# Two-layer graph network on one core: in the dst stage, ScalarE copies the transposed h1 after the normalization instead of before it

### What does this kernel compute?

```python
edge_index = stack([src, dst])
h = maximum(layernorm(x), 0)
# layer 0
u = segment_sum(h[src], dst, N) + segment_sum(edge_attr, dst, N)
hid = relu(u @ W1 + b1)                       # 128 -> 512
o = hid @ W2 + b2 + h
x = x + layernorm(o) * gamma + beta
# layer 1
h = maximum(layernorm(x), 0)
messages = silu(concat([h[src], edge_attr]) @ mw1 + mb1)
aggregated = segment_sum(messages, dst, N)
x = x + h + silu(concat([h, aggregated]) @ uw1 + ub1) @ uw2 + ub2
```

### What does the change do?

In ticks where the newest group, or the next one, is DST (`full`), ScalarE makes the copy `transposed` after the seven normalizing activations of L989 and not before them. That concerns the 17 ticks 27 to 32 and 34, 36, ... 54, in which the group five ticks old is DENSE. In all other ticks, and on all other engines, the order stays as it was.

```diff
--- before.py
+++ after.py
@@ -978,9 +978,10 @@
                         act.wait_ge(u_done, n - 1)
                     act.copy(flat(HT[n % 2]), PS[0][:, 0:GR]).then_inc(ht_done, 1)
 
+                full = is_kind(s, DST) or is_kind(s + 1, DST)
                 if is_kind(s + 1, DST):
                     hidden(2, -1)
-                if is_kind(s - 5, DENSE):
+                if is_kind(s - 5, DENSE) and not full:
                     transposed()
 
                 if exists(s - 2):
@@ -990,6 +991,8 @@
                                              bias=nb[:, 1, u:u + 1], scale=rs[:, 1, u:u + 1])
                     ins.then_inc(n_done, 1)
 
+                if is_kind(s - 5, DENSE) and full:
+                    transposed()
 
                 if is_kind(s, SRC):
                     n = number(s)
```

### What does the profiler show before the change?

One profiled execution on the slowest core, in us unless ns is written; L12 is line 12 of the kernel. 1 busy time (PEld: TensorE's weight loads), 2 busy tenths in 40 slices (PEclk: granted clock), 3 DMA queues, 4 the chain that ended last, 5 costly groups with the idle time before them and its releaser, 6 DMA issues. The chain is left out here.

```text
span 1193.4 us, 14255 instructions
## 1 busy us (share of the span) xinstructions
PE 796.4 (67%) x3728; PEld 511.8 (43%) x3728; DVE 936.3 (78%) x2369; ACT 895.6 (75%) x2004; POOL 756.8 (63%) x808
## 2 busy tenths in 40 slices
PE   2221353444448998898999864589798778899870
PEld 1110232332225565665565552355455435556540
DVE  3689888888996766888888889999999867686410
ACT  0376877868787887889999998799999847686420
POOL 5777667678877665677777700688886000677664
PEclk9999766665568998999999996699999979999995
DMA  5456465555432223433443344767866546776741
GB/s 151 156 139 224 142 214 169 194 176 156 134 99 72 82 79 139 153 111 113 155 166 111 107 170 139 254 208 265 285 240 232 188 149 203 271 248 235 236 157 42
DMA packets 77614, 201.84 MB, mean 169 GB/s; under 512 B 20429, under 2 KB 23366, under 8 KB 77532
## 3 DMA queue, kind: packets, MB, share of 16 engines
q1 hardware_dynamic: 57596, 174.99, 42.8%
q0 software_dynamic: 19936, 25.93, 8.0%
HBM read 110.54 MB, written 96.64 MB: 174 GB/s over the span
## 5 line engine op out<-in xcount | busy, mean ns | idle before, releaser
L959 ACT ACTIVATE work<-x_in,minus_mean_rstd,rstd 128x128 f32<-128x128 f32 x588 | 234.9, 484 | 100.5 <-DVE minus_mean_rstd L1264 100.5
L894 POOL DMA_INDIRECT x_in<-in_x,gather_index x196 | 231.1, 1179 | 58.0 <-issue 57.9
L989 ACT ACTIVATE work<-work,minus_mean_rstd,rstd 128x128 f32<-128x128 f32 x588 | 235.1, 485 | 0.0
L1041 ACT ACTIVATE h<-x,minus_mean_rstd,rstd 128x128 f32<-128x128 f32 x588 | 234.7, 485 | 0.0
L1191 PE MATMUL ps<-h1T,UW 128*128 128x512 f32 x224 | 120.6, 670 | 81.1 <-ACT h1T L979 81.1
L929 POOL DMA_INDIRECT msg_h<-h_dst_scratch,gather_index x98 | 130.7, 1333 | 27.9 <-issue 27.7
L1347 DVE TENSOR_TENSOR y<-ps,x 128x896 f32<-128x896 f32 x56 | 60.6, 1083 | 109.9 <-PE ps L1146 104.1
L300 DVE BATCH_NORM_STATS2 stats<-x_in 128x6 f32<-128x256 f32 x336 | 141.1, 423 | 7.3 <-DMA x_in<-in_x,gather_index 7.3
L909 POOL DMA_INDIRECT map_value<-slot_of_node_scratch,map_index x98 | 115.3, 1176 | 31.1 <-issue 31.1
L878 POOL DMA_INDIRECT slot_of_node_scratch<-map_value,map_index x98 | 116.7, 1190 | 27.8 <-issue 27.8
L1095 PE MATMUL ps<-uT,W 128*128 128x512 f32 x224 | 104.0, 589 | 40.8 <-ACT hidden L971 40.7
(11 more groups left out here) (131 smaller groups left out, 1495.6 us busy)
## 6 DMA issues: line engine op xcount, KB each, us to landing
x_in<-in_x SPq DMA_DIRECT2D x56, 448.0 KB, 4.8
out<-y SPq DMA_DIRECT2D x56, 448.0 KB, 4.9
same_key_row<-same_key_scratch SPq DMA_DIRECT2D x22, 448.0 KB, 6.2
sumT_scratch<-sumT SPq DMA_DIRECT2D x22, 448.0 KB, 4.4
uT<-sumT_scratch SPq DMA_DIRECT2D x22, 448.0 KB, 5.0
e_in<-in_e SPq DMA_DIRECT2D x14, 448.0 KB, 5.4
eT_scratch<-hidden SPq DMA_DIRECT2D x14, 448.0 KB, 4.1
vT_scratch<-vT SPq DMA_DIRECT2D x14, 448.0 KB, 2.9
```

What stands on the lines that cost most here:

```text
L894: pool.indirect_dma_start(out=X[(s + 3) % 4][:, u, :], out_offset=None, in_=x, in_offset=bass.IndirectOffsetOnAxis(ap=IX[n % 2][:, u:u + 1 ...
L959: ins = act.activation(W[s % 4][:, u, :], X[s % 4][:, u, :], ACT.Relu, bias=nb[:, 0, u:u + 1], scale=rs[:, 0, u:u + 1])
L989: ins = act.activation(W[(s - 2) % 4][:, u, :], W[(s - 2) % 4][:, u, :], ACT.Identity, bias=nb[:, 1, u:u + 1], scale=rs[:, 1, u:u + 1])
L1041: ins = act.activation(H1[q % 2][:, u, :], Z[q % 4][:, u, :], ACT.Relu, bias=nb[:, 2, u:u + 1], scale=rs[:, 2, u:u + 1])
```

### What were the times without the change?

| | |
|---|---|
| time, median of 3 runs | 1194.67 us (1189.55 to 1196.01) |
| time of the profiled execution | 1196.01 us |
| its span | 1193.4 us |
| TensorE (PE) matmuls busy | 796.4 us, 67% |
| TensorE weight loads busy | 511.8 us, 43% |
| VectorE (DVE) busy | 936.3 us, 78% |
| ScalarE (ACT) busy | 895.6 us, 75% |
| GpSimd (POOL) busy | 756.8 us, 63% |
| mean granted clock of TensorE | 0.873 of full speed |
| ACT copy h1T, L979 | 56 of 896 ns; idle before them 63.5 us, 41.8 of it for PE L1159 |
| PE product L1191 | 224 of 670 ns; idle before them 81.1 us, for ACT L979 |

### Faster or slower?

Run time went up by 1.3%.

The changed kernel takes 1207.81 us (median of 3 runs, 1204.46 to 1214.26) against 1194.67 us before (1189.55 to 1196.01). Over all timed executions, more than these three, the ratio is 1.0126, with a 95% interval of 1.0094 to 1.0158. The change makes the kernel slower, by about 1.3% and by less than 2%. The profiled execution took 1208.35 us and its span is 1205.7 us, 12.3 us above the 1193.4 us of before.

The account below looks back on a forecast made before the run. ScalarE and TensorE passing the path through hidden activations, TensorE alone in the first six ticks, were taken as the bound. 7 us for ten pairs plus 6 us early, less 1 us overlap, made 12 us: 1207 us, between 1196 and 1215.

Parts of the forecast that it names:

- Nobody waits for the normalizing activations: In 17 ticks ScalarE's seven normalizing activations end 0.8 us earlier, which was to bring nothing.
- Chunk 1 is pushed back 0.7 us a pair: Ten pairs: TensorE's product starts near 657.3, hidden chunk 1's activation near 660.75 instead of 660.05; 7 us in all.
- In the odd ones of the early ticks 27 to 32: Copy starts near 424.8 instead of 422.08; product and aggregation wait about 2 us each, three times: 6 us.
- ScalarE's filled wait in the even early ticks: ScalarE fills its 2.36 us wait for transposes, TensorE gains nothing; rival: ScalarE limits, about 1187 us, faster at chance 0.08.
- The last dst tick only delays silu: Last dst tick: only silu is delayed and the stage behind is limited by VectorE; no cost was counted.
- 1 us off for overlap: Whole kernel: 1 us taken off the summed delays for what overlaps, leaving 12 us and 1207 us.

### Why was the prediction right in sum, and where two of its terms were wrong?

The main cause: the later copy makes TensorE start the product of L1191, which reads the copy, later, and TensorE gives out its work in order, so the product of hidden chunk 1, which stands behind it, comes later too: 7.94 us into a DST tick and not 7.24, though chunk 0, for which it waited before, is activated as early as ever. In the ten even ticks from 34 on, whose pairs (a DST tick and the DENSE tick behind it) are a closed loop of ScalarE, TensorE and VectorE, this costs 0.6 us a pair and, in two pairs, 1.7 us more. With the later copy in those ten ticks alone the kernel took 1201.79 us against 1189.74 us, ratio 1.0100 (1.0058 to 1.0142), of the 1.0126 (1.0094 to 1.0158) of the whole change. With ScalarE's order left as it was and only TensorE's product held back until the normalization is done, the nine pairs of ticks 36 to 53 took 222.3 us, 221.4 in the changed kernel and 212.6 before: the late product is enough. That kernel took 1216.58 us against 1189.74 us, more than the change itself; about half of that excess lies in ticks 28 to 33 (91.6 us against 86.4), where the held product comes later still.

Point by point:

- *Nobody waits for the normalizing activations, so making them 0.8 us earlier brings nothing.* Right. With the activations at their old place and only the product held back a pair took 24.3 us, 24.2 in the changed kernel. And with the later copy in the three even early ticks alone, where ScalarE's waits for the transposes were largest, the kernel took 1191.18 us against 1191.08 us, ratio 1.0003 (0.9977 to 1.0029).
- *Chunk 1 is pushed back 0.7 us a pair, ten times, and none is given back: 7 us.* The mechanism is right. It measured 0.6 us: the product of chunk 1 started 0.7 us later, as forecast, but took 1.67 us and not 1.77; chunk 1 was activated 9.64 us into the tick, 9.05 us before, and the pair went from 23.6 to 24.2 us. What the term left out is the clock: two of the nine pairs took 25.9 us. In them the mean granted clock was 0.89 over the long tick, the product took 2.1 to 2.2 us and that of chunk 1 3.0 us, after TensorE had stood idle for 2.6 to 2.7 us. So the nine pairs cost about 9 x 0.6 + 2 x 1.7 = 8.8 us (221.4 - 212.6 us measured) rather than 9 x 0.7 = 6.3 us. The tenth pair, ticks 34 and 35, was 1.1 us shorter than before, as its long tick had a low clock already before the change (0.67, after it 0.88).
- *In the odd ones of the early ticks 27 to 32 the product and the aggregation behind it wait about 2 us each, 6 us.* The mechanism is right and the size was about twice too large. TensorE stood idle for 1.71 us in each of ticks 29 and 31, which it had not before; tick 33 gave 0.5 us back, and ticks 28 to 33 together grew by 2.9 us (83.5 to 86.4), 2.6 us with the later copy in the early ticks alone. Tick 27 can't be judged to a microsecond, since ticks 26 and 27 come out at 24 or 27 us in kernels that do not differ there. Nor is it shown that this part makes the whole kernel slower: with the later copy in the early ticks alone, ticks 34 and 35 took 23.6 us and not 26.9, at a granted clock of 1.00 in tick 34 and not 0.67, and the kernel took 1192.81 us against 1189.74 us, ratio 1.0023 (0.9997 to 1.0050).
- *ScalarE's filled wait in the even early ticks is no gain, since TensorE is the limit.* Right but for a small rest: the 2.36 us for the transposes became 0.79 us, and 2.16 us of waiting for hidden chunk 0 followed. The later copy in the three even early ticks alone shortened ticks 28 to 33 by 0.9 us.
- *The last dst tick only delays silu, and the stage behind it, limited by VectorE, takes that up.* This step failed. Tick 54, the last DST tick, grew from 9.8 to 13.3 us, and with tick 55 the loss was 3.2 us; with the later copy in tick 54 alone it was 3.1 us. TensorE stood idle for 4.1 us before the product, was then granted half of its clock over the whole product (0.50, that is 1.2 GHz and not 2.4), and the product took 3.35 us where it had taken 1.77. So silu waited 3.45 us, and h1, with the next tick's h, stood behind silu in ScalarE's order. In tick 55 VectorE, busy for 10.8 of the 10.9 us of that tick before the change and so its limit, had to wait 3.00 us for the product behind silu before it could add up y, where it had not waited before; that is why it could not take the delay up. Ticks 56 to 61 took 67.6 us with the later copy in tick 54 alone and 67.2 us before, so the 3.1 us were not given back there. An estimate of the share of the clock: 3.35 - 1.77 = 1.6 us of silu's wait; the other 1.9 us would have been there at the full clock too. The time of that kernel, 1193.05 us against 1189.74 us, ratio 1.0026 (0.9999 to 1.0052), fits this and does not show it by itself.
- *1 us off for overlap, 12 us in all, 1207 us.* Measured 1207.81 us. That the sum came out so close is luck in part. The ten pairs gave 7.7 us (8.7 in nine, -1.1 in the tenth) where 7 was forecast, the early ticks 2.9 us where it was 6, the last DST tick and the one behind it 3.2 us where it was nothing, and the stretches up to tick 28 and from tick 56 on -1.5 us in this pair of traces, where kernels without any difference scatter by more. The overlong early term made room for the last tick, which was not in the sum, and the clock in the middle pairs (3.4 us) was set off in part by pairs 0.1 us shorter than forecast and by the tenth one.

The three parts add up within their intervals. The later copy in ticks 27 to 32 alone measured 1.0023, in ticks 34 to 52 alone 1.0100 and in tick 54 alone 1.0026, together 1.0149, where the whole change measured 1.0126 (1.0094 to 1.0158). Of the three only the middle one is clear of no change by its time.

That ScalarE's own wait for silu holds chunk 1 was the strongest other reading of the pair. With silu put behind chunk 1, the activation of chunk 1 still came 9.65 us into the tick, and the kernel took 1207.95 us against 1191.08 us, ratio 1.0149 (1.0116 to 1.0182). That settles when chunk 1 starts. It does not settle whether the pair would have become shorter with more room on ScalarE, for the edit also uses up ScalarE's other wait. Putting chunk 1 ahead of the product in TensorE's order was not tried.

On the clock, the rows show this: idle for 4.1 us before the product in tick 54, a mean granted clock of 0.66 to 0.67 over the tick and a product of 3.35 us; idle for 1.39 us there before the change, a clock of 1.00 and 1.77 us. The Trainium skill, in "TensorE: Matmul & The Clock Gate", section "Part 1: The HAM clock gate (the "warmup" mystery)", says that the throttled state is the default and that activity is what lifts it. The trace of tick 54 agrees: behind the idle 4.1 us the same product took 3.35 us and not 1.77 us.

### What carries over to other kernels?

When one instruction on an engine is moved back, ask what stands behind its consumer in that engine's order: here a copy of 0.88 us whose direct result had slack held back, through a product of 1.77 us, a chunk that closed the loop of the pipeline. Idle time of an engine that waits for the limiting one is hardly a gain to be had: three waits of 2.4 to 3.5 us that ScalarE filled gave 0.9 us together. Where TensorE is made to stand idle for longer, price the matmuls behind the gap at the half clock too (here 3.35 us and not 1.77). And an engine that limits a stage takes up a delay only if it does not itself wait for the delayed result, as VectorE did here for 3.00 us.

### What did the runs show of the hardware that was not expected?

TensorE stood idle for 2.6 to 2.8 us before the product in every pair of ticks 36 to 53, and the granted clock fell behind it in two of nine pairs of the changed kernel (25.9 us instead of 24.2 us), again in two of nine where only the ten ticks 34 to 52 were changed, and in two of nine with the product held back (26.0 us against 24.3 us). With silu put behind chunk 1 as well, where TensorE stood idle for 1.71 us there, and in the kernel before it happened in none of the nine. The length of this idle time does not decide it alone: with the product held back the clock fell in tick 29 too, after 2.02 us, and the product took 3.10 us, while in tick 31, after 2.01 us, it took 1.74 us; and in the kernel before it fell in tick 34, after 2.45 us. Here are window rows of the changed kernel (duration, then busy time and count of PE, PEld, DVE, ACT and POOL, granted clock, DMA share, GB/s), a usual tick and one of the long ones:

```profile
535.80:549.00 13.20, 9.49 (x39) 5.13 (x38) 12.61 (x34) 11.75 (x25) 8.87 (x10) 1.00 0.11 29
608.40:623.40 15.00, 11.29 (x40) 5.75 (x39) 12.67 (x35) 11.81 (x26) 10.04 (x14) 0.89 0.11 31
```

TensorE's matmuls in the long one (L1194 is the product, L1098 the hidden chunks):

```profile
614.78 2.14 PE L1194 MATMUL ps<-h1T,UW 128*128 128x512 f32 x4 [2.62 <-ACT h1T L979]
616.71 3.03 PE L1098 MATMUL ps<-uT,W 128*128 128x512 f32 x4
620.84 1.77 PE L1098 MATMUL ps<-uT,W 128*128 128x512 f32 x4 [1.10 <-ACT hidden L971]
```

The product took 2.14 us and hidden chunk 1 3.03 us, against 1.77 and 1.67 us in the usual tick: the clock fell while the product ran and was back at the next chunk. Why it was these pairs and not the others, no run shows.
